# Denominators of three attentions: ones beside the values and a shuffle in the last, a sum of two exponential blocks on GpSimd in the first two

### What does this kernel compute?

```python
scores = einsum('bhqd,bhkd->bhqk', q, k) * DK ** -0.5          # twice, 8 heads of 32
attn = softmax(scores, axis=-1)
o = einsum('bhqk,bhkd->bhqd', attn, v)
...
scores = einsum('bhqd,bhkd->bhqk', q, k) * scale + alibi_bias  # last, 16 heads of 16, causal
attn = softmax(scores, axis=-1)
ctx = einsum('bhqk,bhkd->bhqd', attn, v)
```

### What was edited?

In the last attention the halves of a strip that held zeros beside the values hold ones, so that one product gives values in one half and sums in the other; the ones matmuls are dropped there. The even and the odd unit of a pair go to two banks; two ACT copies with a half's mask ("keep") and two DVE multiply-adds ("join") put the pair together, and a DVE shuffle ("swap") turns the halves of the sums. In the first two attentions GpSimd adds block 1 of a unit to block 0 ("pa"), once block 0 has been multiplied with the values; the ones multiply block 2 and this sum, and come behind the values of block 2. The plan is made anew, with a start of 15 in place of 10 us for each sample.

```diff
-PACE = {0: 10, 1: 10, FIN: 10}
+PACE = {0: 15, 1: 15, FIN: 15}
...
-                pv = add(("pv", U, kt), "pe", n / 300 + .03, e + v, pv, mode="cols",
-                         take=[("bank", ("o", two)), ("bank", ("d", two))] if first and kt == 0 else [],
-                         drop=[("pt", (U, kt))] + ([("V", J)] if (g, kt) == (G - 1, NT - 1) else []))
-            if final:
-                k = g // 2 if fin else g
-                add(("sums", J, k), "act", .95, [("pv", U, NT - 1)], take=[("rd", (J, k))], drop=[("bank", ("d", two))])
+                last = not fin and kt == NT - 1
+                if last:
+                    e.append(add(("pa", U), "pool", pool_us(4 * T), [("pv", U, 0)] + raised, drop=[("pt", (U, 1))]))
+                raised = e
+                pv = add(("pv", U, kt), "pe", n / 600 * (3 if last else 1) + .03, e + v, pv, mode="cols",
+                         take=[("bank", ("od"[g % 2 if fin else last], two))] if kt == 0 or last else [],
+                         drop=([("pt", (U, kt))] if fin or kt else []) + ([("pt", (U, 0))] if last else []) + ([("V", J)] if (g, kt) == (G - 1, NT - 1) else []))
+            k = g // 2 if fin else g
+            if fin and g % 2 == 0:
+                add(("keep", J, k), "act", 2 * act_us(T), [("pv", U, NT - 1)], take=[("rd", (J, k)), ("rt", ("n", J, k))],
+                    drop=[("bank", ("o", two))])
+            elif fin:
+                add(("join", J, k), "dve", 2 * dve_us(T), [("pv", U, NT - 1), ("keep", J, k)], drop=[("bank", ("d", two))])
+                add(("swap", J, k), "dve", dve_us(T) + .1, [("join", J, k)])
+            if not fin or g % 2:
+                add(("sums", J, k), "act", .95, [("swap", J, k) if fin else ("pv", U, NT - 1)],
+                    take=[] if fin else [("rd", (J, k))], drop=[] if fin else [("bank", ("d", two))])
                 add(("nrm", J, k), "dve", dve_us(T), [("sums", J, k)],
-                    take=[("rt", ("n", J, k))] + ([("a", (J, 2))] if k == 0 else []),
-                    drop=[("bank", ("o", two)), ("rd", (J, k))])
+                    take=([] if fin else [("rt", ("n", J, k))]) + ([("a", (J, 2))] if k == 0 else []),
+                    drop=([] if fin else [("bank", ("o", two))]) + [("rd", (J, k))])
...
+                    two, into = ((J, g // 2), "od"[g % 2]) if p == FIN else (U, "o")
                     q0 = TT * kt if p == FIN else 0
                     src = pt[SLOT["pt", (U, kt)]]
                     if kt == 0:
                         for i in range(NT):
                             if due := new("vf_done" if p == FIN else "v_done", (J, i)):
                                 pe.wait_ge(*due)
-                        if first:
-                            if due := new(*bank_read("o", two)):
-                                pe.wait_ge(*due)
-                            if due := new(*bank_read("d", two)):
-                                pe.wait_ge(*due)
+                        if due := new(*bank_read(into, two)):
+                            pe.wait_ge(*due)
                     for j in range(4):
                         col = 512 * kt + 256 * (g % 2) + 128 * (g // 2) if p == FIN else D * kt + 128 * g
-                        pe.matmul(bank("o", two)[32 * j:32 * j + 32, q0:T],
-                                  vs[SLOT["V", J]][0:TT, col + 32 * j:col + 32 * j + 32], src[0:TT, j, q0:T],
-                                  start=first and kt == 0, stop=final and kt == NT - 1)
-                    for j in range(4):
-                        mm = pe.matmul(bank("d", two)[32 * j:32 * j + 32, q0:T],
-                                       ones_pv[0:TT, 1 + g % 2 if p == FIN else 0, :], src[0:TT, j, q0:T],
-                                       start=first and kt == 0, stop=final and kt == NT - 1)
+                        mm = pe.matmul(bank(into, two)[32 * j:32 * j + 32, q0:T],
+                                       vs[SLOT["V", J]][0:TT, col + 32 * j:col + 32 * j + 32], src[0:TT, j, q0:T],
+                                       start=kt == 0, stop=kt == NT - 1)
+                    if p != FIN and kt == NT - 1:
+
+                        if due := new(*bank_read("d", two)):
+                            pe.wait_ge(*due)
+                        for j in range(4):
+                            pe.matmul(bank("d", two)[32 * j:32 * j + 32, 0:T], ones_pv[0:TT, 0:32], src[0:TT, j, 0:T],
+                                      start=True, stop=False)
+                        if due := new("summed", (U,)):
+                            pe.wait_ge(*due)
+                        src = pt[SLOT["pt", (U, 0)]]
+                        for j in range(4):
+                            mm = pe.matmul(bank("d", two)[32 * j:32 * j + 32, 0:T], ones_pv[0:TT, 0:32], src[0:TT, j, 0:T],
+                                           start=False, stop=True)
                     mm.then_inc(sems["o_full"], 1)
...
+                if kind == "keep":
+                    J, x = at
+                    if due := new("o_full", ((J, 2 * x), NT - 1)):
+                        act.wait_ge(*due)
+                    if BEFORE["rd", at] is not None:
+                        if due := new("r_done", ("n", *BEFORE["rd", at])):
+                            act.wait_ge(*due)
+                    act.activation(rden[SLOT["rd", at]][:], bank("o", at)[:, 0:T], ACT.Copy, scale=second_half
+                                   ).then_inc(sems["kept"], 1)
+                    if due := new(*rt_read(("n", J, x))):
+                        act.wait_ge(*due)
+                    act.activation(rt[SLOT["rt", ("n", J, x)]][:, 0:T], bank("o", at)[:, 0:T], ACT.Copy, scale=first_half
+                                   ).then_inc(sems["kept"], 1)
...
+                    act.activation(rden[n][:], rden[n][:] if J[0] == FIN else bank("d", two)[:, 0:T], ACT.Ln
+                                   ).then_inc(sems["den"], 1)
...
+                    to = rt[SLOT["rt", tag]][:, 0:T]
+                    dve.tensor_tensor(to, to if J[0] == FIN else bank("o", at)[:, 0:T], rden[SLOT["rd", at]][:],
                                       ALU.mult).then_inc(sems["r_done"], 1)
+                if kind == "join":
+
+                    J, x = at
+                    if due := new("kept", at):
+                        dve.wait_ge(*due)
+                    if due := new("o_full", ((J, 2 * x + 1), NT - 1)):
+                        dve.wait_ge(*due)
+                    for to, half in ((rden[SLOT["rd", at]][:], first_half), (rt[SLOT["rt", ("n", J, x)]][:, 0:T], second_half)):
+                        dve.scalar_tensor_tensor(out=to, in0=bank("d", at)[:, 0:T], scalar=half, in1=to, op0=ALU.mult,
+                                                 op1=ALU.add).then_inc(sems["joined"], 1)
+                if kind == "swap":
+                    t = rden[SLOT["rd", at]][:]
+                    if due := new("joined", (at, 0)):
+                        dve.wait_ge(*due)
+                    dve.stream_shuffle(t, t, [(y + 16) % 32 for y in range(32)]).then_inc(sems["joined"], 1)
...
-                        pool.memset(v_view(J)[:, :, r, :, 1 - r, :], 0.0).then_inc(sems["v_zero"], 1)
+                        pool.memset(v_view(J)[:, :, r, :, 1 - r, :], 1.0).then_inc(sems["v_one"], 1)
...
+                if kind == "pa":
+                    U = k[1]
+                    if due := new("o_full", (U, 0)):
+                        pool.wait_ge(*due)
+                    for j in range(4):
+                        if due := new("exp", (U, 1, j)):
+                            pool.wait_ge(*due)
+                    one, two = (pt[SLOT["pt", (U, kt)]][0:TT, :, 0:T] for kt in range(2))
+                    pool.tensor_tensor(one, one, two, ALU.add).then_inc(sems["summed"], 1)
...
+    vec[:, 30], vec[:, 31] = np.arange(128) % 32 < 16, np.arange(128) % 32 >= 16
```

More of the change, by code:

```diff
@@ L58 @@
 WAT["exp"] = ([R1, R3], NE * D, 128)
-V_B1, V_G1, V_H1, V_G2, V_H2, V_BQ, V_F1 = 0, 4, 8, 12, 16, 20, 28
+V_B1, V_G1, V_H1, V_G2, V_H2, V_BQ, V_F1, V_HALF = 0, 4, 8, 12, 16, 20, 28, 30
 R_BV, R_B2, R_BO, R_F2 = 0, 2, 3, 5
@@ L235, in network @@
             two = (J, g // 2) if fin else U
-            first, final = (g % 2 == 0, g % 2 == 1) if fin else (True, True)
             p1 = None
@@ L492 @@
 SIGNALS = ("g_full", "s_full", "t_full", "o_full",
-           "x_hi", "r_hi", "hi", "vf_done", "nm_row", "exp", "den", "ln_log", "ln_rstd", "sc_done", "w_split_hi",
-           "r_done", "lo", "v_done", "x_done", "s_max", "ln_st", "ln_mv", "h_done", "gate", "hot", "w_split_lo",
+           "x_hi", "r_hi", "hi", "vf_done", "nm_row", "exp", "kept", "den", "ln_log", "ln_rstd", "sc_done", "w_split_hi",
+           "r_done", "lo", "v_done", "x_done", "s_max", "joined", "ln_st", "ln_mv", "h_done", "gate", "hot", "w_split_lo",
            "sorted", "m_done",
            "lnb_ok", "bias_ok",
-           "x_lo", "r_lo", "x_bias", "v_zero", "causal")
+           "x_lo", "r_lo", "x_bias", "v_one", "causal", "summed")
```

(64 more changed lines are left out.)

### Where does the old version spend its time?

The page is one execution under the profiler, slowest core; times in us unless marked ns, Lnnn a source line. Parts: engine busy times, 40 slices in busy tenths (PEclk is TensorE's granted clock), DMA queues, the critical chain, the costliest instruction groups (busy, mean ns, idle before and its releaser), DMA issues.

```text
span 2233.4 us, 41962 instructions
## 1 busy us (share of the span) xinstructions
PE 2068.2 (93%) x15894; PEld 1561.9 (70%) x15894; DVE 1472.1 (66%) x3511; ACT 1197.6 (54%) x2668; POOL 630.0 (28%) x649
## 2 busy tenths in 40 slices
PE   4899999999998999999999899999999999888777
PEld 4777777777776676666666677777777777666455
DVE  5667767767778477777776665656655665765456
ACT  2366565555554666565665565655666566332322
POOL 2312223223321121121111122222222222144666
PEclk9999999999999899999999999999999999898788
DMA  3553443344355427644545555555565555235342
GB/s 112 144 142 97 133 118 84 91 131 112 102 136 147 125 78 202 156 132 119 160 123 136 122 116 132 104 115 111 117 124 112 111 121 122 48 77 126 110 129 82
DMA packets 117280, 265.87 MB, mean 119 GB/s; under 512 B 19609, under 2 KB 79770, under 8 KB 117065
## 3 DMA queue, kind: packets, MB, share of 16 engines
q1 hardware_dynamic: 108137, 238.09, 43.4%
q0 software_dynamic: 8944, 25.11, 3.9%
HBM read 163.17 MB, written 103.42 MB: 119 GB/s over the span
## 4 chain that ended last, share of the span: by engine, by line
PE 71%; DMA 10%; DVE 7%; issue 4%; POOL 3%; ACT 3%; SPq 1%; POOLq 0%; DVEq 0%; ACTq 0%
PE ps L976 26%; PE ps L1119 11%; PE ps L1149 10%; PE ps L1084 9%; PE ps L1153 8%; DMA qk_st<-ali 3%; DVE const L1597 3%; DMA xres<-xkeep 2%; PE ps L1051 2%; PE ps L1089 2%; PE ps L1106 1%; SPq L905 1%; POOL stage L1831 1%; DMA out_dram<-stage,const 1%; ACT qk_st L1357 1%
## 5 line engine op out<-in xcount | busy, mean ns | idle before, releaser
L1597 DVE TENSOR_REDUCE const<-ps 125x1 f32<-125x375 f32 (+2 forms) x1216 | 644.6, 561 | 268.2 <-PE ps L1089 162.7
L1370 ACT ACTIVATE stage<-ps 125x375 f32<-125x375 f32 (+1 forms) x1216 | 543.6, 502 | 309.8 <-PE ps L1119 302.0
L1084 PE MATMUL ps<-qk_st 96*125 96x376 f32 (+2 forms) x1536 | 428.5, 346 | 27.7 <-DMA qk_st<-ali 13.7
L1119 PE MATMUL ps<-qk_st 100*125 100x376 f32 (+2 forms) x1536 | 408.0, 344 | 13.3 <-ACT qk_st L1357 5.9
L1084 PEld LDWEIGHTS ps<-qk_st 96*125 96x125 f32 x1536 | 261.7, 192 | 128.6 <-issue 65.2
L1119 PEld LDWEIGHTS ps<-qk_st 100*125 100x125 f32 x1536 | 254.5, 192 | 97.5 <-issue 46.5
L1149 PE MATMUL ps<-stage,vs 125*32 125x375 f32 (+2 forms) x3072 | 289.2, 449 | 13.2 <-POOL stage L1849 10.3
L1153 PE MATMUL ps<-stage,const 125*32 125x375 f32 (+2 forms) x3072 | 280.3, 437 | 0.0
L976 PE MATMUL ps<-a_hi,w_lo 128*128 128x376 f32 (+2 forms) x608 | 212.0, 349 | 33.6 <-DVE w_lo L1451 23.6
L1357 ACT CAST qk_st<-ps 4x750 fp32r<-4x750 f32 x256 | 189.5, 776 | 87.9 <-PE ps L1106 85.0
L1794 POOL TENSOR_TENSOR a_lo<-rt,a_hi 128x375 fp32r<-128x375 f32 x96 | 95.1, 990 | 465.9 <-ACT a_hi L1308 465.6
(11 more groups left out here) (135 smaller groups left out, 3371.9 us busy)
## 6 DMA issues: line engine op xcount, KB each, us to landing
qk_st<-scr SPq DMA_DIRECT2D x192, 376.0 KB
scr<-b_hi SPq DMA_DIRECT2D x192, 188.0 KB, 2.0
scr<-b_lo SPq DMA_DIRECT2D x192, 188.0 KB, 2.2
qk_st<-scr SPq DMA_DIRECT2D x192, 188.0 KB
xkeep<-xres SPq DMA_DIRECT2D x32, 384.0 KB
xres<-xkeep SPq DMA_DIRECT2D x32, 384.0 KB, 3.2
hn<-xT_dram SPq DMA_DIRECT2D x16, 375.0 KB, 5.4
keep<-hn SPq DMA_DIRECT2D x12, 360.0 KB
```

Source lines behind the costliest of these rows:

```text
L1084: mm = pe.matmul(bank(*k)[0:TT, cols * x:cols * (x + 1)], q_st[n][0:MROW, j + x, TT * i:TT * i + TT], k_st[n][0:MROW, j + x, 0:cols], star ...
L1119: mm = pe.matmul(bank(*k)[0:TT, (TP - q0) * x:(TP - q0) * (x + 1)], k_st[n][0:MROW + 4, j + x, TT * kt:TT * kt + TT], q_st[n][0:MROW + 4, ...
L1370: act.activation(pt[SLOT["pt", (U, kt)]][0:TT, j:j + w, q0:T], src[:, :, q0 % 2:q0 % 2 + T - q0], ACT.Exp, scale=SCALE[p]).then_inc(sems[" ...
L1597: dve.tensor_reduce(nmx[n][0:TT, 4 * i + j:4 * i + j + w], bank("S", *at)[0:TT, 0:w * cols].rearrange("p (x n) -> p x n", x=w)[:, :, 0:n_] ...
```

### What were the times without the change?

| | before |
|---|---|
| median of 3 runs | 2234.58 us (2228.29 to 2238.73) |
| profiled execution | 2235.16 us, span 2233.4 us |
| TensorE busy | 2068.2 us (93%) |
| DVE, ACT, GpSimd busy | 1472.1, 1197.6, 630.0 us |
| mean granted TensorE clock | 0.957 of full speed |

### What happened to the run time?

New time over old: 0.9253, so faster.

The changed kernel takes 2066.9 us (2064.2 to 2072.1) against 2235.5 us of the kernel before: ratio 0.9253, interval 0.9223 to 0.9282, 168.6 us faster. The forecast was 2095 us, within 2050 to 2145.

What follows compares the result with a forecast made beforehand. The prediction took TensorE as the bound, busy 2068.2 of 2233.4 us. Matmuls with ones removed, 160 us, less 20 us for new waits gave 140 us off: 2095 us, range 2050 to 2145.

Steps and rivals of the forecast that it cites:

- 160 us of matmuls with ones off the path: TensorE, all three attentions: matmuls with ones taken away, 106.7 us in the last and 53.5 us in the first two.
- 20 us of new waits: Whole kernel: an allowance of 20 us for new waits, taken off the 160 us saved to leave 140 us.
- forecast 53.5 us: First two attentions: one multiplication with ones in three goes, a third of 160.6 us of TensorE time.
- exponential buffers that are held longer: First two attentions: first of four exponential buffers held until the sum, so exponentials run less far ahead; no separate size.
- the rival: TensorE waits out 64 GpSimd additions (217 us) and the last attention's longer chain (80 us): 2372 us; slower given 0.03.
- the longer chain: Last attention, 32 pairs: copies, multiply-adds and shuffle lengthen the chain to the output projection by some 2 us.

### Why was the prediction right in its time and wrong in its sum?

The forecast of 2095 us lay 28 us above the measured 2066.9 us, but its sum (160 us of matmuls with ones off the path, less 20 us of new waits) is not what happened.

**Main cause.** The products with ones of the last attention went away, under a plan that takes the four units of a sample in a row; and that plan also reaches the last attention sooner. The plan sets the starts of two samples 15 in place of 10 us apart. This alone, without the new arithmetic, took 2189.1 us, against 2232.9 us of the kernel before in the same round. The last attention's part on top of it made 2063.2 us, as fast as the whole change; the GpSimd part on top of that start gave 2193.1 us, nothing. Dropping the ones needs the new order: with the old start the last attention's part alone took 2240.7 us and the whole change 2246.1 us, both no faster than the kernel before.

**The step left out: the plan's start.** The prediction gave the change from 10 to 15 us no price. It is worth 44 us without the new arithmetic and 179 us with it (2246.1 against 2066.9 us). By the profiled executions it acts in two places. Ahead of the last attention it brings 42.5 us by itself. The stretch up to there, in the kernel before and with the new start alone (busy us of PE, PEld, DVE, ACT, POOL, then granted clock):

```profile
0.00:1289.60 1289.60, 1214.58 (x8656) 902.34 (x8657) 909.42 (x2192) 722.41 (x1622) 299.94 (x249) 0.97 0.47 127
```

```profile
0.00:1247.10 1247.10, 1177.21 (x8683) 902.53 (x8684) 906.37 (x2216) 720.42 (x1627) 301.15 (x251) 0.99 0.49 131
```

TensorE does nearly as many matmuls there, idles 69.9 in place of 75.0 us, and its granted clock is 0.99 in place of 0.97; which part of the new order does this stays open.

From there to the end the new start alone is worth 6 us (943.8 to 937.6), but 138 us once the ones of the last attention are gone (945.2 to 807.2). With the old start the transfers for the first half of a sample's units come ahead of the second half of the sample before. Between 1300 and 1800 us, TensorE of the kernel before covers this with 485.4 us of work. In the whole change with the old start it works 441.8 us and waits, most of all for those transfers (26.3 us), and the granted clock falls from 0.99 to 0.88, that is, part of the time is spent at 1.2 in place of 2.4 GHz. With the new order TensorE works 497.4 of the 500 us at 0.97. What the loss is made of shows in the kernel with the last attention's part alone, from its first causal block to the first expert tile, with the old start and with the new:

```profile
1293.40:1981.60 688.20, 608.95 (x4567) 485.33 (x4567) 448.62 (x1087) 415.96 (x926) 174.24 (x243) 0.91 0.52 107
```

```profile
1247.90:1797.00 549.10, 542.67 (x4490) 441.71 (x4489) 443.29 (x1068) 404.29 (x898) 171.41 (x240) 0.99 0.62 132
```

The old order takes 139.1 us longer for nearly as many matmuls: 72.8 us are idle time of TensorE, and 66.3 us are longer busy time, at a granted clock of 0.91 against 0.99. So what the arithmetic saved came back as idle time and as slower matmuls, about half each. The Trainium skill, "TensorE: Matmul & The Clock Gate", section "What's actually happening", says that the throttled clock is the default state and that activity releases it. These rows agree, since the order that leaves TensorE idle is the one with the lower clock; but a low clock also stands beside little idle time (0.65 with 38.1 of 40 us busy, in the kernel after, shown below). That the order of the transfers makes them late, and no other difference of the two plans, is argued from the waits and not shown by a run.

**The size of the ones' rows.** The prediction took the busy time of the line with ones, 280.3 us in all, as what its removal frees. Neighbouring strips overlap on TensorE, and the busy time of a line counts the overlap with the line ahead: in the kernel before, records of the ones begin at 1511.97 us, while those of the values last until 1512.15.

```profile
1511.31 0.84 PE L1149 MATMUL ps<-stage,vs 125*32 125x375 f32 x8
1511.97 0.81 PE L1153 MATMUL ps<-stage,const 125*32 125x375 f32 x8
```

The chain of waits of the kernel before, which counts each stretch once (start, us, line), shows what a step of eight records costs with 250, 125 and 375 columns:

```profile
1501.45 0.56 PE ps L1149 x8
1502.01 0.42 PE ps L1153 x8
...
1503.21 0.35 PE ps L1149 x8
1503.56 0.21 PE ps L1153 x8
...
1511.38 0.77 PE ps L1149 x8
1512.15 0.63 PE ps L1153 x8
```

By these few steps, an estimate, the last attention's ones cost 64 x (0.63 + 0.42 + 0.21) = 80.6 us, not 119.7 (the prediction counted 106.7 of them), and a third of the first two's 64 x 0.63 = 40 us, not 53.5. From the first causal block to the first expert tile, the last attention's part took off 85.6 us (634.7 to 549.1). It also took 44.8 us off the phase behind, which the new start alone had lengthened from 258.6 to 302.9 us; there the last causal blocks had come as late as 2142.6 us of 2184.7, and with the ones gone they came at 1991.5 of 2055.1. By the planned order of TensorE with the new start alone, the last sample's products come behind the 39th of 43 expert tiles, and with the ones gone, behind the 19th to the 32nd. So at least a part of the 44.8 us is the plan's, and no run tells how much.

**The first two attentions: forecast 53.5 us, measured nothing.** TensorE is freed of some 40 us, and the last attention begins at 1244.9 us with the addition and at 1247.9 us without it. The prediction looked for the price of the addition in waits, for the sum and for exponential buffers that are held longer. For the sum there is none: TensorE idles 0.0 us ahead of the product that needs it. But narrowing the addition from 3411 to 406 ns, with all orders and waits kept, brought 24.8 us, 22.8 of them ahead of the last attention. The stretch up to there, with the full and with the narrow addition:

```profile
0.00:1244.90 1244.90, 1158.21 (x8173) 884.99 (x8173) 945.22 (x2214) 718.03 (x1627) 519.23 (x314) 0.98 0.49 131
```

```profile
0.00:1222.10 1222.10, 1148.71 (x8173) 879.48 (x8173) 915.17 (x2213) 717.32 (x1627) 327.34 (x313) 0.99 0.50 134
```

The same number of matmuls takes 13.3 us less idle time and 9.5 us less busy time. The idle time is spent on DVE. In these stretches TensorE waits for DVE, without the one wait for the first weights, 37.6 us with the full addition and 23.4 with the narrow one (18.0 with no addition at all); for ACT, which makes the exponentials and would show buffers that come free late, it waits 5.7 and 6.7 us. The largest waits for DVE, first with the full, then with the narrow addition:

```profile
PE ps L1001 <- DVE a_lo L1626: 19.3, 12, 5.4
PE ps L1109 <- DVE const L1660: 5.7, 8, 2.0
PE ps L1144 <- DVE const L1660: 5.6, 4, 2.8
```

```profile
PE ps L1001 <- DVE a_lo L1626: 16.7, 11, 6.1
PE ps L1109 <- DVE const L1660: 1.1, 4, 0.3
```

Most of what DVE loses is in its normalization, which reads and writes SBUF: 453 ns on average with no addition, 547 with the full and 457 with the narrow one. In the first 1245 us DVE has 945.3 us of work with the addition and 908.6 without it. One normalization of 3.10 us ends at 375.69 us, just behind the addition beside it, which ends at 375.54:

```profile
372.59 3.10 DVE L1618 TENSOR_SCALAR hn<-xres,mv,rstd 125x256 f32<-125x256 f32 x1
372.15 3.39 POOL L1914 TENSOR_TENSOR stage<-stage 125x1500 f32<-125x1500 f32 x1 [1.52 <-ACT stage L1402]
```

The Trainium skill, "SBUF — State Buffer", section "SBUF: two separate sides", says that GpSimd and some operations of DVE (those in a mode with two ports, or with two inputs in SBUF beside a GpSimd operation that reads SBUF) share a pair of ports under an exclusive lock, and that whichever starts second waits out the whole instruction. These two rows agree; in which mode the normalization ran no run shows. So the trace puts 13 of the 22.8 us on DVE; the 9.5 us of busy time, at a granted clock of 0.98 and 0.99, stay open, as do some 14 of the 40 us, since even with the narrow addition the last attention begins only 25.8 us earlier than without any.

The rest was lost behind. From the first causal block to the first expert tile the kernel after takes 14.9 us longer than that with the last attention's part alone (564.0 against 549.1 us, one execution of each), and with the narrow addition it takes 563.9. So this comes with the plan that has the addition, and not with its length. TensorE idles no more there (4.5 and 6.4 us), but its granted clock is 0.96 against 0.99; it is lowest at the end of the stretch, 0.65 with TensorE shown busy for 38.1 of 40 us:

```profile
1760.00:1800.00 40.00, 38.10 (x210) 29.79 (x208) 31.18 (x85) 10.94 (x22) 5.24 (x7) 0.65 0.26 50
```

**The 20 us for new waits, and the rival.** The prediction took 20 us for new waits. In the last attention the two copies, two multiply-adds and the shuffle cost no time that shows: TensorE is busy 493.6 of 500 us with that part alone, and the multiply-adds and the shuffle take 577 to 604 ns each on DVE. The strongest way to a slower end (TensorE waits out every addition and the longer chain, 2372 us) did not come: no wait for an addition is in the trace. That the forecast time came near is luck of the terms: the plan's 44 us and the last attention's 126 us together are 170, where the sum had 107 and 53 less 20.

### What carries over to other kernels?

A line's busy time is not the price of removing it where its records overlap with their neighbours: take the time from the chain of waits. Price every line of a diff, the constants of a schedule too: work taken off a bound engine is only worth its time if the order keeps that engine fed, and the same edit here was worth 0 us in one order and 126 us in another. Work moved to GpSimd in SBUF can have a second price on DVE operations between SBUF tensors: here on the normalization, where it shows as longer instructions of DVE, and as waits for DVE on the engine behind.

### What did the runs show of the hardware that was not expected?

A DVE normalization of 256 columns with a median of 405 ns lasted up to 3593 ns in the kernel where GpSimd adds for 3411 ns, and up to 2056 ns in that with the last attention's part alone, where GpSimd's longest frequent operation takes 1834 ns on average. Not every DVE operation is touched: those that read PSUM kept their time (the split's subtraction 540 ns before, 537 after), and so did the normalization's statistics, though they read and write SBUF (416 and 417 ns).

Taking matmuls away made the others slower: in the old order the granted clock between 1300 and 1800 us fell from 0.99 to 0.93 with the last attention's ones gone, and to 0.88 with the whole change (there in the slowest of ten executions).
